# A pre-norm decoder layer on eight cores: projection weights in two parts, one over counts by an fp32r product, warm-ups on zeros, interleaved scales

### Which function is being tuned?

```python
def attn(x, ...):                       # rank R = 64, D = 256; no softmax
    Q, K = x @ WQ.T, x @ WK.T
    invQ, invK = Q @ Winv.T, K @ Winv.T
    counts = arange(1, T + 1)[None, :, None]
    z = cumsum(x, axis=1) / counts
    fwd_r = Q @ V_b * cumsum(K @ W_b, axis=1)
    inv_r = cumsum(invK @ V_b, axis=1) * (invQ @ W_b)
    tri_r = Q @ V_t * cumsum(K @ W_t, axis=1) * (z @ X_t)
    out = (fwd_r @ U_b.T + alpha_bi * inv_r @ U_b.T + alpha_tri * tri_r @ U_t.T) / counts + biases
    return out @ WO.T
def xattn(h, memory, ...):              # memory: 77 rows of context
    n = rmsnorm(h); v_pool = concat([n, memory])
    attn = softmax(mask(n @ q_w.T @ (v_pool @ k_w.T).T / 16))
    alpha = sigmoid(h @ gate_w.T + gate_b)
    return (1 - alpha) * h + alpha * (attn @ v_pool)
def ffn(x, w_gate, w_up, w_down):       # 256 -> 704 -> 256
    # every linear quantises both operands to FP4 (E2M1) in blocks of 16 with scale max|x| / 6
    return fp4_linear(silu(fp4_linear(x, w_gate)) * fp4_linear(x, w_up), w_down)
x = x + attn(ln(x)); x = x + xattn(ln(x)); x = x + ffn(ln(x))
```

### What was edited?

The projection weights are made in two parts. `make_direct(m)` makes those without the inner product (128 columns for K and for Q), `make_through_inner` those with it (64 columns each, both m, bank 3). The rank weights are loaded ahead of `winv`, and each has its own semaphore. `spread_inverse_counts`, its row and its load go: `counts_in` now holds four rows, counts at partitions 0 and 32, one over counts at 64 and 96, and the fourth projection takes 128 output rows and adds a third product, fp32r, of `spread` (ones in the right 64 columns of rows 64 and 96) with `counts`. DVE replaces partitions 96 on by what fp32r rounding left (`counts_low_row`). The warm-ups take zeros, 17 instead of 6. DVE's constants are immediates. The scale tables are interleaved. `ctxT` shares memory with `xy`. The lists of PE, ACT, DVE and POOL are in a new order.

```diff
-        w_scales = sb("w_scales", [P, 4, W_ALL // QBLOCK])
+        w_scales = sb("w_scales", [P, W_ALL // QBLOCK, 4])
-        x_scales = sb("x_scales", [P, PAIRS, 3, XB])
+        x_scales = sb("x_scales", [P, PAIRS, XB, 3])
...
-            return w_scales[:, row, lo // QBLOCK:(lo + n) // QBLOCK]
+            return w_scales[:, lo // QBLOCK:(lo + n) // QBLOCK, row]
...
+            load(rkq[:, :, :, 0:2 * R], d_ranks_w, in_ranks)
             load(winv[:], d_winv, in_inner)
-            load(rkq[:, :, :, 0:2 * R], d_ranks_w, in_inner)
...
-            load(inv_row, d_count_rows[0:1, :], in_inv_row)
             load(X[:, HALF:TILES, :], d_x[:, HALF:TILES, :], in_x[2])
             sp.wait_ge(c_counts, 1)
-            load(counts_in[0:1, :], d_count_rows[1:2, :], in_counts)
-            load(counts_in[TURN:TURN + 1, :], d_count_rows[1:2, :], in_counts)
+            for row, part in enumerate((1, 1, 0, 0)):
+                load(counts_in[row * TURN:row * TURN + 1, :], d_count_rows[part:part + 1, :], in_counts)
...
+            after(g.memset(zeros16[:], 0.0))
+            g.sem_inc(c_zeros, 1)
             after(g.memset(ident[:], 0.0))
...
             def clear_counts():
                 after(g.memset(counts_in, 0.0))
+                after(g.memset(spread[:].bitcast(F32), 0.0))
+                for row in (2 * TURN, 3 * TURN):
+                    after(g.memset(spread[row:row + 1, R:P].bitcast(F32), 1.0))
                 g.sem_inc(c_counts, 1)
...
+            def direct_copy(m):
+                act.wait_ge(direct_made, m + 1)
+                copy(proj[:, m, :].rearrange("p (g n) -> p g n", g=2)[:, :, 0:2 * R],
+                     ps[:, 1 + m, 0:4 * R].rearrange("p (g n) -> p g n", g=2)).then_inc(proj_copied, 1)
+            def through_inner_copy():
+                act.wait_ge(through_inner_made, 1)
+                copy(proj[:, :, :].rearrange("p m (g n) -> p m g n", g=2)[:, :, :, 2 * R:3 * R],
+                     ps[:, 3, 0:4 * R].rearrange("p (m g n) -> p m g n", m=KD, g=2)).then_inc(proj_copied, 1)
...
             def keep_warm(n):
-                pe.wait_ge(c_ident16, 1)
+                pe.wait_ge(c_zeros, 1)
                 for _ in range(n):
-                    mm(ps[:, 3, :].rearrange("p (a n) -> p a n", n=P), ident16[:], ident16[:].unsqueeze(1).broadcast_to([P, 4, P]),
+                    mm(ps[:, 3, :].rearrange("p (a n) -> p a n", n=P), zeros16[:], zeros16[:].unsqueeze(1).broadcast_to([P, 4, P]),
                        start=True, stop=True)
+            def make_direct(m):
+                pe.wait_ge(in_ranks, 16)
+                pe.wait_ge(in_proj, 16)
+                for g, w in enumerate((wk, wq)):
+                    for k in range(KD):
+                        last = mm(ps[:, 1 + m, g * 2 * R:(g + 1) * 2 * R], w[:, k, m * P:(m + 1) * P], rkq[:, k, g, 0:2 * R],
+                                  start=(k == 0), stop=(k == KD - 1))
+                last.then_inc(direct_made, 1)
...
+            def make_through_inner():
+                pe.wait_ge(in_proj, 16)
                 pe.wait_ge(inner_copied, 1)
+                for m in range(KD):
+                    for g, w in enumerate((wk, wq)):
+                        for k in range(KD):
+                            last = mm(ps[:, 3, (2 * m + g) * R:(2 * m + g + 1) * R], w[:, k, m * P:(m + 1) * P], rkq[:, k, g, 2 * R:3 * R],
+                                      start=(k == 0), stop=(k == KD - 1))
+                last.then_inc(through_inner_made, 1)
...
             def project(h, t):
                 pe.wait_ge(xnT_copied, 2 * h + 2)
-                pe.wait_ge(proj_copied, KD)
+                pe.wait_ge(proj_copied, 2 if t in (0, 2) else 3)
...
+                if t == 3:
+                    pe.wait_ge(counts_low, 1)
+                    pe.wait_ge(c_counts, 1)
+                    last = mm(o, spread[:], counts[:, half_cols(h)], start=False, stop=True)
                 last.then_inc(projected, 1)
...
+            def counts_low_row():
+                ve.wait_ge(counts_copied, 1)
+                left = counts[3 * TURN:P, :]
+                v.tensor_tensor(left, counts_in[3 * TURN:P, :], left.bitcast(F32), ALU.subtract).then_inc(counts_low, 1)
...
-                v.tensor_scalar(joint_scales(2, j), joint_scales(0, j), c_tie, c_floor, ALU.mult, ALU.max).then_inc(w_scale_made, 1)
-                v.tensor_scalar(joint_scales(1, j), joint_scales(0, j), c_sixth, c_floor, ALU.mult, ALU.max).then_inc(w_scale_made, 1)
+                v.tensor_scalar(joint_scales(2, j), joint_scales(0, j), TIE_DOWN / FP4_TOP, SCALE_FLOOR, ALU.mult, ALU.max).then_inc(w_scale_made, 1)
+                v.tensor_scalar(joint_scales(1, j), joint_scales(0, j), 1.0 / FP4_TOP, SCALE_FLOOR, ALU.mult, ALU.max).then_inc(w_scale_made, 1)
```

551 lines of the change are left out of this document (260 added, 291 removed).

### What does the profiler show before the change?

How to read it: one execution, slowest core, us unless ns; L and a number is a source line. 1 busy time by engine, 2 the same in 40 slices (tenths; PEclk the granted TensorE clock), 3 DMA queues, 4 the chain that set the end, 5 groups by cost and what they waited for, 6 DMA issues and landing times.

```text
span 127.7 us, 1655 instructions; the slowest of 8 cores (124.7 to 127.7 us)
## 1 busy us (share of the span) xinstructions
PE 110.0 (86%) x430; PEld 71.4 (56%) x430; DVE 91.8 (72%) x258; ACT 61.4 (48%) x131; POOL 78.2 (61%) x119
## 2 busy tenths in 40 slices
PE   3429997999969929986499999999989998999991
PEld 1024994542263718863387666784854544867680
DVE  0343651989999999999934695559599699979511
ACT  4004344274040069263969685765343829674410
POOL 5504200459992599488966799778724496982600
PEclk9975569999999999999869999999999999999999
DMA  3899999300000000000000000000000000010111
GB/s 64 174 342 252 305 338 331 157 4 0 0 5 0 0 3 0 0 0 0 3 3 5 0 0 0 0 0 0 0 0 0 5 0 0 0 44 0 41 41 41
DMA packets 3494, 6.89 MB, mean 54 GB/s; under 512 B 718, under 2 KB 2075, under 8 KB 3358
## 3 DMA queue, kind: packets, MB, share of 16 engines
q1 hardware_dynamic: 3486, 6.80, 17.6%
HBM read 6.27 MB, written 0.52 MB: 53 GB/s over the span
## 4 chain that ended last, share of the span: by engine, by line
PE 43%; DVE 19%; POOL 11%; issue 10%; ACT 7%; DMA 5%; SPq 1%; DVEq 0%; POOLq 0%
PE ps L1035 6%; PE ps L1122 5%; DMA rkq<-rank_weights 5%; PE ps L921 4%; PE ps L1070 4%; PE ps L890 4%; PE ps L1094 3%; POOL powers L435 3%; PE ps L897 2%; PE ps L1057 2%; PE ps L993 2%; POOL V L441 2%; DVE sums L1266 2%; PE ps L881 2%; POOL raw L458 2%
## 5 line engine op out<-in xcount | busy, mean ns | idle before, releaser
L1094 PE MATMUL ps<-wgu,xqT 128*128 128x512 f32 (+1 forms) x48 | 20.3, 561 | 0.7 <-ACT xqT L594 0.7
L445 POOL TENSOR_TENSOR raw<-raw,w_scales 128x352 f32<-128x352 f32 (+1 forms) x12 | 9.4, 803 | 10.5 <-DVE w_scales L1417 10.5
L921 PE MATMUL ps<-nT,proj 128*128 128x512 f32 (+1 forms) x32 | 15.2, 604 | 0.7 <-ACT proj L594 0.7
L1094 PEld LDWEIGHTS ps<-wgu,xqT 128*128 128x128 f32 x48 | 8.6, 190 | 8.3 <-issue 5.7
L485 POOL TENSOR_TENSOR ht<-hy,h_rounder 128x256 f32<-128x256 f32 (+2 forms) x8 | 6.7, 852 | 7.4 <-ACT h_rounder L594 7.2
L1122 PE MATMUL ps<-wd,hqT 128*128 128x256 f32 x48 | 11.2, 379 | 0.0
L449 POOL TENSOR_TENSOR raw<-raw,w_rounder 128x352 f32<-128x352 f32 (+1 forms) x12 | 10.4, 886 | 0.9 <-ACT w_rounder L594 0.8
L453 POOL TENSOR_TENSOR raw<-raw,w_rounder 128x352 f32<-128x352 f32 (+1 forms) x12 | 10.4, 874 | 0.1
L458 POOL TENSOR_TENSOR raw<-raw,w_scales 128x352 f32<-128x352 f32 (+1 forms) x12 | 9.6, 813 | 0.2
L1122 PEld LDWEIGHTS ps<-wd,hqT 128*128 128x128 f32 x48 | 8.8, 190 | 1.5 <-issue 0.5
L921 PEld LDWEIGHTS ps<-nT,proj 128*128 128x128 f32 (+1 forms) x32 | 5.0, 176 | 8.1 <-issue 7.4
(11 more groups left out here) (150 smaller groups left out, 266.6 us busy)
## 6 DMA issues: line engine op xcount, KB each, us to landing
raw<-ffn_weights SPq DMA_DIRECT2D x2, 704.0 KB, 12.1
att_in<-attention_weights SPq DMA_DIRECT2D x1, 1024.0 KB, 10.8
raw<-ffn_weights SPq DMA_DIRECT2D x1, 768.0 KB, 14.7
X<-x_tiles SPq DMA_DIRECT2D x2, 256.0 KB, 4.8
wqk<-wk_wq SPq DMA_DIRECT2D x1, 512.0 KB, 6.3
X<-x_tiles SPq DMA_DIRECT2D x1, 512.0 KB, 7.8
y_tiles<-X SPq DMA_DIRECT2D x4, 128.0 KB, 1.7
winv_sb<-winv SPq DMA_DIRECT2D x1, 256.0 KB, 5.7
```

The source lines that it names most:

```text
L445: g.tensor_tensor(blocks(piece(q)), blocks(piece(q)), wide(piece_scales(3, q)), ALU.mult).then_inc(w_scaled, 1)
L921: last = mm(ps[0:m, 4 * h + t, :], proj[:, k, t * P:t * P + m], nT[:, k, half_cols(h)], start=(k == 0), stop=(k == KD - 1))
L1094: last = mm(ps[:, c, 0:2 * n].rearrange("p (t n) -> p t n", t=2), xqT[:, s, k, :], gate_up_w[:, :, k, lo:lo + n], start=(k == 0), stop=(k ...
```

### What were the times without the change?

| | us |
|---|---|
| median of 3 runs | 130.92 (129.82 to 140.99) |
| profiled execution, device time | 129.51 |
| its span on the slowest core (core 2) | 127.7 |
| spans of the 8 cores | 124.7 to 127.7 |

### What happened to the run time?

Change in run time: -3.6%.

The change makes the kernel faster: median 127.53 us (4 runs, 125.46 to 136.02) against 130.54 us for the kernel before on the same chip (4 runs), ratio 0.964 with a 95% interval of 0.954 to 0.974. Ratio and interval leave out disturbed executions, which raise this median more than the other (the medians alone give 0.977). The profiled execution took 125.46 us, span 123.7 us on core 5, so 1.8 us lie around the span, as before.

A forecast was written before the change was run, and what follows sets the result against it. Bounds: projection start, DVE to gate(3), then PE, with POOL's fourth joint ready in time. gate(3) at 67.0, logits(2) 67.1 + 15.5 = 82.6, 3.7 us earlier than 86.3: 129.5 - 3.7 = 125.8 us; range 124.0 to 128.0, 8 in 10 121.0 to 131.5.

The forecast's parts named there:

- The front: Up to the first projection: upper clock from 8.8 us and no inverse-count spreading, projection at 15.9 us against 19.84.
- The 0.4 us that were put on `counts_low_row`: DVE ahead of the first scan: this added instruction moves the scan's start from 17.6 to 18.0 us.
- rival B: Front: warm-ups don't hold the upper clock over the DMA wait; projections at 20.3, total 130.2 us; chance 0.16.
- DVE to `gate(3)`: DVE bounds from the first scan to gate(3), which ends at 67.0 us, with 64.8 and 70 as ends.
- the immediates save nothing that can be counted: DVE instructions: immediates in place of constant columns gain 0 us, with 0 to 1 us as ends.
- The 46.8 us: DVE from first scan to gate(3): old 43.1 plus 2.0 plus 2.6 less 0.9 us, before 2.2 of added waits.
- The interleaving: Scale tables on DVE: a four-element step brings no gain beside busy POOL, with 3.7 us as the other end.
- 15.5 us from `logits(2)` to `gate_up(0, 0)`: PE-bound stretch: same work as before with PE full, so gate_up(0, 0) starts at 67.1 + 15.5 = 82.6 us.
- The tail: From gate_up(0, 0) to the last matmul: stays 38.7 us.
- A: DVE scales: interleaving does avoid POOL waits, gate(3) at 63.3, total 122.1, say 122.4 us; chance 0.20.
- C: DVE queue: gate(2) and gate(3) late behind mix_slot(0), gate(3) at 74.0, decisive from 70.7, total 132.8 us; chance 0.10.
- D: POOL ahead of gate_up(0, 0): its idling takes back the gain, gate_up at 85 to 86, total 129 us; chance 0.08.

The follow-up runs named there:

- a_warm6: The kernel after the change with six warm-ups in place of seventeen, nothing else; 131.09 us median.
- b_warm17: The kernel before the change with seventeen warm-ups on zeros in place of six on the identity, nothing else; 128.06 us median.
- a_nosplit: The kernel after with the weight products again in one piece of 192 columns each; 125.42 us median, ratio 0.953.
- g_best3: g_best2 with the counts' loads, ScalarE's copy of them and counts_low_row moved ahead; 119.63 us median, ratio 0.923.
- a_oldorder: The kernel after, with the PE, DVE, ACT and POOL orders of the kernel before from the first projection on; 126.25 us median, ratio 0.955.
- o_flat: a_oldorder with the two scale tables contiguous again; 127.0 us median.
- a_fill12_9: The kernel after with nine products of zeros ahead of queries(0) and twelve ahead of logits(2); 123.2 us median, ratio 0.933.
- a_gate: The kernel after with DVE's gate(2) and gate(3) moved up right behind gate_mixed(0); 123.52 us median, ratio 0.943.
- g_best2: The kernel after with twenty-three warm-ups, a_gate's order, zero products in three PE waits, and weight products in one piece; 119.72 us median, ratio 0.920.

### Why the prediction came out, step by step

**The front: right in size, and in its main reason, the clock.** Seventeen warm-ups of 5.89 us (some 6 were taken), inner product 1.13 (1.1), first projection 15.86 (15.9), first scan 18.03 (18.0). `a_warm6` and `b_warm17` show that the clock carries it, `a_nosplit` that the split saves nothing. Of the two things that the prediction says pay, the clock and the removed spreading of the inverse counts, only the clock shows in the sum: `b_warm17` keeps the spreading (1.07 us at the upper level) and makes the weights in one piece (2.77 us), and comes from the inner product to the first projection in 7.32 us on core 3, the kernel after in 7.29 on core 5. What the removed product gives, the split's 4.14 us take. The fp32r product was recorded with 0.80 us, twice, so 1.6 us and not the 0.2 to 1.0 for both (0.63 for the first by the start of the next record). The 0.4 us that were put on `counts_low_row` are 0.15 (`g_best3`). Missed was how thin the cover is: rival B was written for the slowest core, and it did come on one or two cores in the profiled executions of six other kernels with seventeen warm-ups.

**DVE to `gate(3)`: 67.0 forecast, 63.65 measured, and below the 64.8 that was kept as the lower end.** The step that failed is the sentence that the immediates save nothing that can be counted (0 taken, 0 to 1 as ends). They are worth 2.65 us of that stretch and 0.55 of the tail. The prediction looked at what an instruction still costs (0.1 to 0.2 us) and put no number on what its constants had cost, about 0.1 us on each of 25 instructions of an engine that bounds the stretch. The waits are the second, smaller miss. The 46.8 us held 1.03 us of them already (43.12 less 42.09 busy), and 2.2 were added: 3.2 against 1.93 measured, and not the ones named. The orders cost a little more than counted: 3.7 us were taken, and DVE is busy for 43.7 us in after against 39.5 in `a_oldorder`.

**The interleaving: right.** In after a scale that waits for POOL takes 0.55 to 0.91 us, and `o_flat` shows no gain from the interleaving in the stretch. The Trainium skill, "VectorE: DVE Perf Modes", section "What auto-detection actually checks", names for the two-port mode the place and the outermost dimensions of the operands and no step of fp32 elements; with contiguous tables too a scale beside POOL takes up to 0.88 us (`o_flat`), so the trace agrees that the step changes nothing. Of the price that "SBUF — State Buffer" ("Door 1: The DMA port swizzle") puts on a step of 16 bytes the runs show at most 0.02 us: uncontended 0.16 and 0.18 us contiguous, 0.18 and 0.20 interleaved.

**15.5 us from `logits(2)` to `gate_up(0, 0)`: failed.** It was 19.08 on core 5 and 17.57 in the mean. The prediction carried the figure over from a kernel in which PE had 4 us or more of backlog and never waited ahead of `logits(2)`. In the kernel after PE is through with its backlog at 61.11 us, ahead of `gate(3)`, and waits 2.68 us, and on six cores of eight the granted clock fell. `a_fill12_9` fills this wait and the one ahead of `queries(0)` and changes nothing else, and gives 15.98 to 16.00 on every core; `a_gate` shortens it to 0.52 us and gives 16.47. Half a microsecond of the miss is the order itself, with PE's waits for `probT` and the fourth joint. It was in reach: the prediction named the clock as the front's lever and asked nowhere what the new waits behind it would do, though the earlier trace rows show 0.93 over 62.3 to 86.1 us, and PE's timeline there has a wait of 2.63 us ahead of its `gate(3)`.

The two errors, 3.3 us too late at `gate(3)` and 3.6 us too short behind it, cancel on the slowest core: `gate_up(0, 0)` at 82.87 against 82.6. The time came out by that and not by its reasons.

**The tail:** 38.24 for 38.7; the immediates are the difference. **The rivals.** A did not come: the scales wait as before. C's place was right, its numbers were not: the queue ahead of `gate(2)` costs 2.9 us (`a_gate`) and not 9.2, and it decides from 61.11 us, where PE's backlog ends, and not from 70.7. D came in part: POOL started at 30.41 us (30.8 was taken), was busy 41.3 us (41.0) and idle 10.0 until the fourth joint, which was turned at 82.77, within the 72.7 to 83.9 of the prediction, and is what `gate_up(0, 0)` waits for at last. That costs 0.65 us, and 0.75 in `g_best2`, where it is the next thing to work on; what another order of POOL would give no run shows. What stays open is which core keeps the upper level behind the same wait: core 7 did behind 2.70 us and core 5 did not behind 2.68; behind 1.97 us none did in after and six of eight in `a_gate`.

### What carries over to other kernels?

Ask of each wait of TensorE that a change opens what the clock does behind it, and fill it with products of zeros in a free PSUM bank: here that was worth about as much as the whole change (3.7 us), and with the front's wait filled too it made the eight cores alike (spans within 0.5 us in `g_best2`). Multiply a small difference per instruction by their number on the engine that bounds the stretch before calling it nothing. Where a start has two conditions, look at both ends: a wait that the profile puts down to "issue" can be that of a semaphore. A result that agrees in its total may still hold two errors: compare mark by mark.
